# All nine 128-column blocks of a row transposed by VectorE, and every second rope piece handled by ScalarE and GpSimd

## The edit

VectorE turns all 9 blocks, and the whole row goes by DMA (288 KB in place of 224 KB per transfer); TensorE's transposes, their copies by ScalarE and the slowT buffers are gone. One of VectorE's two turns of a group now stands between the maxima of the long and the short rows. Rope pieces after the 13th alternate: every second one (on_pool) is copied out of PSUM by ScalarE into raw, and GpSimd multiplies it; the rest are multiplied by VectorE as before. The rope pieces use PSUM bank 4 in place of bank 7, are issued ahead of the short scores in place of behind them, and wait for their own bank's reader only. The rope table gets a third row, so that the products come in an order in which one GpSimd addition of 128x512 replaces a subtraction and an addition of 128x256. There are three zig buffers in place of four. Declarations of buffers and semaphores are left out of this diff in part.

```diff
@@ -75,7 +72,19 @@
 def rope_bank(e):
-    return 6 + e % 2 if e < LATER else 7
+    return 6 + e % 2 if e < LATER else 4
+
+
+def on_pool(e):
+    return e >= LATER and e % 2 == 0
+
+
+def pool_before(e):
+    return sum(on_pool(n) for n in range(e))
+
+
+def dve_before(e):
+    return e - pool_before(e)
 PAD = E // 2
@@ -148,12 +157,15 @@
...
+                sel_raw = sb("sel_raw", [P, ECH * P], f32, once)
             cT = sb("cT", [P, B * S], bf16, early)
         prob = [[sb(f"prob{s}{a}", [P, (QB + 1) * P], f32) for a in range(2)] for s in range(2)]
-        zig = [sb(f"zig{s}", [P, 4, 2, FAST, 32], f32) for s in range(RING4)]
-        fastT = [sb(f"fastT{s}", [P, 4, 2, FAST, 32], f32) for s in range(RING4)]
-        slowT = [sb(f"slowT{s}", [P, 2, SLOW, P], f32) for s in range(SLOTS)]
+        zig = [sb(f"zig{s}", [P, 4, 2, QB + 1, 32], f32) for s in range(ZIGS)]
+        fastT = [sb(f"fastT{s}", [P, 4, 2, QB + 1, 32], f32) for s in range(RING4)]
+        raw = sb("raw", [P, 2, 2, QW], f32)
         oT = [sb(f"oT{s}", [P, 2 * P], f32) for s in range(2)]
         scaled = [sb(f"scaled{s}", [P, 2, 2, P], f32) for s in range(2)]
@@ -176,6 +188,11 @@
             return [(r, kb) for r in (0, 2) for kb in range(blocks_of(k, r))]
+
+        def turns(e):
+
+            two = rope[:, 0:2, quarter(e)]
+            return bass.AP(two.tensor, two.offset, [two.ap[0], [S, 2], two.ap[1], two.ap[2]])
         def halves(bank, t):
@@ -239,7 +257,7 @@
                 if k >= RING4:
                     sp.wait_ge(pv_done, k - RING4 + 1)
                 for qi in range(4):
-                    sp.dma_start(fastT[s][:, qi], zig[s][32 * qi:32 * qi + 32]).then_inc(in_fast[s], 16)
+                    sp.dma_start(fastT[s][:, qi], zig[k % ZIGS][32 * qi:32 * qi + 32]).then_inc(in_fast[s], 16)
             sp.wait_ge(first_act, 11)
             for c in range(4):
@@ -352,7 +370,7 @@
                 tokens = bass.ds(n // QUADS * S + z % 4 * QW, QW)
                 for t in range(2):
                     to = ps[:, rope_bank(e), t * QW:(t + 1) * QW]
-                    w = 2 * (n % QUADS) + t
+                    w = 2 * (n % QUADS) + 1 - t
                     if z < 4:
                         last = nc.tensor.matmul(to, wqT[:, w, :], xT[:, tokens], start=True, stop=True)
                     else:
@@ -428,42 +446,24 @@
                 pe.wait_ge(max_done, 4 * k + 1)
                 scores(k, 2, 0)
-            def turn_slow(k):
-                pe.wait_ge(exp_done, 4 * k + 4)
-                if k:
-                    pe.wait_ge(slow_act, k)
-                else:
-                    pe.wait_ge(added, 2 * BLOCKS)
-                for a in range(2):
-                    for n in range(SLOW):
-                        at = FAST + n
-                        last = nc.tensor.transpose(ps[:, 4, (SLOW * a + n) * P:(SLOW * a + n + 1) * P],
-                                                   prob[k % 2][a][:, at * P:(at + 1) * P], ident[:])
-                last.then_inc(slow_pe, 1)
-
             def products(k):
                 s, first = k % RING4, QB * (unit_of(k) // QUADS)
-                pe.wait_ge(slow_act, k + 1)
                 pe.wait_ge(in_fast[s], SWAPS * (k // RING4 + 1))
                 if k == 0:
                     pe.wait_ge(in_latp, 64)
+                    pe.wait_ge(rope_dve, LATER)
                 if k:
                     pe.wait_ge(o_done, k)
                 for at, (r, kb) in enumerate(packed_blocks(k)):
                     for a in range(2):
                         to = ps[HD * a:HD * a + HD, 6, (r // 2) * P:(r // 2 + 1) * P]
-                        if at < FAST:
-                            values, probs = latp, fastT[s][:, :, a, at, :]
-                        else:
-                            values, probs = lat, slowT[k % SLOTS][:, a, at - FAST, :]
-                        last = nc.tensor.matmul(to, values[:, first + kb, :], probs, start=(at == 0),
-                                                stop=(at == QB))
+                        last = nc.tensor.matmul(to, latp[:, first + kb, :], fastT[s][:, :, a, at, :],
+                                                start=(at == 0), stop=(at == QB))
                 last.then_inc(pv_done, 1)
             def project(k):
                 m0 = unit_of(k) % QUADS * 2 + pair_of(k)
                 pe.wait_ge(o_done, k + 1)
-                pe.wait_ge(rope_dve, min(k + LAG + 1 + LATER, PIECES * UNITS))
                 if k:
                     pe.wait_ge(scaled_done, 4 * k)
                 for c in range(2):
@@ -512,15 +512,16 @@
                     long_scores(k + 1)
                 if k >= LAG + 1:
                     project(k - LAG - 1)
-                if 0 <= k < GRPS:
-                    turn_slow(k)
+                for e in pieces_at(k):
+                    if e == LATER:
+                        pe.wait_ge(added, 2 * BLOCKS)
+                    elif on_pool(e - 1):
+                        pe.wait_ge(rope_act, pool_before(e))
+                    else:
+                        pe.wait_ge(rope_dve, dve_before(e))
+                    rotary(e)
                 if k + 1 < GRPS:
                     short_scores(k + 1)
-                for e in pieces_at(k):
-                    if k >= LAG + 1:
-                        pe.wait_ge(scaled_done, 4 * (k - LAG - 1) + 2)
-                    pe.wait_ge(rope_dve, e)
-                    rotary(e)
                 if LAG <= k < GRPS + LAG:
                     products(k - LAG)
@@ -629,20 +630,22 @@
                 nc.scalar.activation(row, row, ACT.Exp, bias=negmax[:, col:col + 1], scale=-1.0,
                                      accum_out=den[:, col:col + 1]).then_inc(exp_done, 1)
-            def copy_slow(k):
-                act.wait_ge(slow_pe, k + 1)
-                if k >= SLOTS:
-                    act.wait_ge(pv_done, k - SLOTS + 1)
-                copy(slowT[k % SLOTS][:], ps[:, 4, :].rearrange("p (a c n) -> p a c n", a=2, c=SLOW)).then_inc(slow_act, 1)
+            def copy_rope(e):
+                act.wait_ge(rope_pe, e + 1)
+                if pool_before(e) >= 2:
+                    act.wait_ge(rope_pool, pool_before(e) - 1)
+                copy(raw[:, pool_before(e) % 2], ps[:, rope_bank(e), :].rearrange("p (t n) -> p t n", t=2)).then_inc(rope_act, 1)
             for k in range(-1, GRPS + LAG + 1):
                 if k >= LAG + 1:
                     scale_rows(k - LAG - 1)
                 if k + 1 < GRPS:
                     softmax_exp(k + 1, 0)
+                for e in pieces_at(k):
+                    if on_pool(e):
+                        copy_rope(e)
+                if k + 1 < GRPS:
                     softmax_exp(k + 1, 1)
-                if 0 <= k < GRPS:
-                    copy_slow(k)
                 if LAG <= k < GRPS + LAG:
                     copy_output(k - LAG)
                 if k + 1 < GRPS:
@@ -696,8 +699,7 @@
                 dve.wait_ge(rope_pe, e + 1)
                 halves_ = ps[:, rope_bank(e), :].rearrange("p (t n) -> p t n", t=2)
                 nc.vector.tensor_tensor(prod[:, e % 2], halves_.unsqueeze(2).broadcast_to([P, 2, 2, QW]),
-                                        rope[:, :, quarter(e)].unsqueeze(1).broadcast_to([P, 2, 2, QW]),
-                                        ALU.mult).then_inc(rope_dve, 1)
+                                        turns(e), ALU.mult).then_inc(rope_dve, 1)
             dve.wait_ge(first_act, 10)
@@ -816,10 +817,10 @@
             def turn_fast(k, a):
                 dve.wait_ge(exp_done, 4 * k + a + 3)
-                if k >= RING4:
-                    dve.wait_ge(in_fast[k % RING4], SWAPS * (k // RING4))
-                nc.vector.transpose(zig[k % RING4][:, :, a].rearrange("p c b n -> p b c n"),
-                                    prob[k % 2][a][:, 0:FAST * P].rearrange("p (b c n) -> p b c n", b=FAST, c=4))\
+                if k >= ZIGS:
+                    dve.wait_ge(in_fast[(k - ZIGS) % RING4], SWAPS * ((k - ZIGS) // RING4 + 1))
+                nc.vector.transpose(zig[k % ZIGS][:, :, a].rearrange("p c b n -> p b c n"),
+                                    prob[k % 2][a][:].rearrange("p (b c n) -> p b c n", b=QB + 1, c=4))\
                     .then_inc(zig_done, 1)
             for w in range(PASSES):
@@ -840,13 +841,15 @@
                 if 0 <= k and k + 1 < GRPS:
                     row_max(k + 1, 0)
                     row_max(k + 1, 1)
+                if k >= 0:
+                    turn_fast(k, 0)
                 if k + 1 < GRPS:
                     row_max(k + 1, 2)
                     row_max(k + 1, 3)
                 for e in pieces_at(k):
-                    turn(e)
+                    if not on_pool(e):
+                        turn(e)
                 if k >= 0:
-                    turn_fast(k, 0)
                     turn_fast(k, 1)
                     reciprocals(k)
@@ -872,17 +875,22 @@
             def rotate(e):
                 n, z = e // PIECES, e % PIECES
```

(43 more changed lines are left out.)

## What the kernel has to compute

```python
q = einsum('bsd,qd->bsq', xn, wq)                  # 16 heads x 64
kv_latent = einsum('bsd,ld->bsl', xn, w_kv_down)   # 64 wide
k = einsum('bsl,ql->bsq', kv_latent, w_k_up)
v = einsum('bsl,ql->bsq', kv_latent, w_v_up)
q = q * cos + rotate_half(q) * sin                 # rotate_half: [-second half, first half]
k = k * cos + rotate_half(k) * sin
scores = einsum('bhsd,bhtd->bhst', q, k) / sqrt(64) + causal
out = einsum('bhst,bhtd->bhsd', softmax(scores), v)
return einsum('bsq,dq->bsd', out, wo)
```

## The kernel as it stood

| | before |
|---|---|
| time, median of 3 runs | 548.92 us |
| span of the profiled execution | 551.2 us |
| TensorE busy (matmuls) | 514.3 us, 93% |
| TensorE weight loads | 363.5 us, 66% |
| VectorE busy | 445.0 us, 81% |
| ScalarE busy | 366.2 us, 66% |
| GpSimd busy | 194.3 us, 35% |
| q1, the DMA queue that carries fastT and qk | 81.49 MB, 61.3% of the 16 engines' span |
| zig to fastT | 256 transfers of 224.0 KB, 4.0 us each to landing |

### Profiler output for the unedited kernel

How to read it: one execution, slowest core, us unless ns; L and a number is a source line. 1 busy time by engine, 2 the same in 40 slices (tenths; PEclk the granted TensorE clock), 3 DMA queues, 4 the chain that set the end, 5 groups by cost and what they waited for, 6 DMA issues and landing times.

```text
span 551.2 us, 13026 instructions
## 1 busy us (share of the span) xinstructions
PE 514.3 (93%) x4651; PEld 363.5 (66%) x4658; DVE 445.0 (81%) x921; ACT 366.2 (66%) x972; POOL 194.3 (35%) x271
## 2 busy tenths in 40 slices
PE   3799999997799999999999999999999999999985
PEld 2657767764376776676667766676667676766764
DVE  5495735438899999999999998999999999988860
ACT  2365232235587777777878777777778778888873
POOL 2103502201244444444444444444444444332323
PEclk9689999999799999999999999999999999999999
DMA  9510000600677778777777877777878777788773
GB/s 276 149 39 2 0 1 0 153 1 5 142 182 181 177 193 197 176 182 186 191 171 179 191 198 178 173 174 177 212 186 190 187 175 191 193 207 218 161 182 101
DMA packets 55040, 83.76 MB, mean 152 GB/s; under 512 B 10544, under 2 KB 50368, under 8 KB 54848
## 3 DMA queue, kind: packets, MB, share of 16 engines
q1 hardware_dynamic: 52416, 81.49, 61.3%
q10 hardware_dynamic: 2560, 1.45, 0.9%
HBM read 5.84 MB, written 1.05 MB: 12 GB/s over the span
## 4 chain that ended last, share of the span: by engine, by line
PE 87%; issue 4%; DVE 4%; ACT 2%; DMA 1%; DVEq 0%; POOLq 0%; SPq 0%; POOL 0%; ACTq 0%
PE ps L411 28%; PE ps L459 25%; PE ps L357 6%; PE ps L487 5%; PE ps L440 5%; PE ps L505 5%; PE ps L472 4%; PE ps L359 2%; PE ps L327 1%; PE ps L360 1%; DMA acc<-x 1%; PE ps L373 1%; PE ps L489 1%; PE ps L392 1%; PE ps L332 1%
## 5 line engine op out<-in xcount | busy, mean ns | idle before, releaser
L808 DVE CUSTOM_DVE_ANT_0 prob<-ps,mask 128x1024 f32<-128x1024 f32 (+7 forms) x256 | 181.0, 754 | 32.2 <-PE ps L411 30.0
L629 ACT ACTIVATE prob<-prob,negmax 128x1024 f32<-128x1024 f32 (+7 forms) x256 | 196.3, 776 | 14.0 <-DVE negmax L808 14.0
L411 PE MATMUL ps<-qk 64*128 64x512 f32 (+3 forms) x768 | 161.0, 524 | 13.6 <-DVE negmax L808 12.7
L893 POOL TENSOR_TENSOR acc<-acc,scaled 128x256 f32<-128x256 f32 x128 | 93.4, 729 | 158.6 <-ACT scaled L532 153.5
L821 DVE STREAM_TRANSPOSE zig<-prob 128x896 f32<-128x896 f32 x128 | 134.0, 1085 | 0.0
L459 PE MATMUL ps<-fastT,latp 128*64 128x128 f32 x1792 | 112.0, 276 | 0.4 <-issue 0.4
L411 PEld LDWEIGHTS ps<-qk 64*128 64x128 f32 x768 | 63.8, 187 | 69.8 <-issue 40.8
L459 PEld LDWEIGHTS ps<-fastT,latp 128*64 128x64 f32 x1792 | 96.5, 137 | 17.2 <-issue 13.2
L884 POOL TENSOR_TENSOR roped<-prod 128x256 f32<-128x256 f32 x64 | 46.8, 730 | 152.6 <-DVE prod L698 152.6
L532 ACT ACTIVATE scaled<-ps,rden 128x128 f32<-128x128 f32 x256 | 73.0, 367 | 40.8 <-PE ps L472 40.8
L698 DVE TENSOR_TENSOR prod<-ps,rope 128x1024 f32<-128x1024 f32 x64 | 78.1, 1221 | 3.0 <-PE ps L357 1.6
(11 more groups left out here) (116 smaller groups left out, 437.4 us busy)
## 6 DMA issues: line engine op xcount, KB each, us to landing
fastT<-zig SPq DMA_DIRECT2D x256, 224.0 KB, 4.0
qk<-roped SPq DMA_DIRECT2D x112, 128.0 KB, 3.6
qk<-roped SPq DMA_DIRECT2D x8, 256.0 KB, 5.0
acc<-x SPq DMA_DIRECT2D x2, 512.0 KB, 5.5
rope<-c_rope SPq DMA_DIRECT2D x1, 1024.0 KB, 10.7
wq_raw<-wq ACTq DMA_DIRECT2D x1, 512.0 KB, 6.6
wo_raw<-wo ACTq DMA_DIRECT2D x1, 512.0 KB, 7.7
sel_raw<-c_sel SPq DMA_DIRECT2D x1, 512.0 KB, 7.1
```

Source lines behind the costliest of these rows:

```text
L411: mm = nc.tensor.matmul(to, qk[p][half, 0, rows], qk[p][half, 1, lo:hi], start=True, stop=True)
L629: nc.scalar.activation(row, row, ACT.Exp, bias=negmax[:, col:col + 1], scale=-1.0, accum_out=den[:, col:col + 1]).then_inc(exp_done, 1)
L808: nc.vector.tensor_tensor_reduce(row_sb(k, r), row_ps(k, r), mask[:, S - width:], -1.0, 3e38, ALU.add, ALU.min, accum_out=negmax[:, col:co ...
L893: nc.gpsimd.tensor_tensor(rows, rows, scaled[k % 2][:, a], ALU.add).then_inc(ad_done, 1)
```

## Timing with the edit

The kernel now needs 6.2% more time.

| | before | after |
|---|---|---|
| time, median | 549.06 us (548.21 to 552.15, 4 runs) | 585.06 us (581.0 to 589.03, 4 runs) |
| ratio to before | | 1.0617 (95% interval 1.0557 to 1.0677) |
| span of the profiled execution | 551.2 us | 579.2 us |
| one group, 200 to 500 us | 6.38 us | 6.90 us |
| bytes of the queue q1, 200 to 500 us | 55.54 MB | 62.84 MB |

The time of a group is 300 us divided by a quarter of the transfers from zig to fastT issued in them (188 before, 174 after; four make a group). 64 groups at 0.52 us more are 33 us; the two medians differ by 36 us, the two profiled executions by 28 us. The loss lies in the attention.

What follows compares the result with a forecast made beforehand. TensorE and VectorE were taken to share the bound, with DMA as third limit. A group falling from 6.5 to about 6.15 us, 64 times 0.35, saves 22 us: 549 to 527 us, 8 times in 10 between 516 and 543.

Steps and rivals of the forecast that it cites:

- The bound before: Attention before the change: TensorE and VectorE share the bound, busy 98.14 and 92.71 of 100 us, each waiting for the other.
- The work on the engines: Attention, per group after the change: TensorE about 5.6 us, VectorE about 6.0 us; GpSimd, 44% busy, has room.
- A turn of 1152 columns: VectorE's turn with two more blocks: from 1085 ns for 896 columns to about 1.37 us, 0.57 us more per group.
- GpSimd's multiply: Rope multiply of 128x1024 given to GpSimd every second group: about 2.9 us, from 728 ns for 256 columns.
- TensorE's remainder: TensorE's work per group without the transposes and the rope projection's wait for ScalarE's scaling: about 5.6 us.
- The DMA limit: Attention's transfers of blocks and heads: 1.44 MB per group at 242 GB/s, about 6.0 us, as much as VectorE.
- The way to the other side: DMA queues hold only about nine tenths of the rate, groups wait for fastT at 6.65 us: 558 us; slower, chance 0.11.

## Afterwards

### Why the prediction was wrong

The main cause: the change turns all nine blocks by VectorE, so the bytes that DMA carries per group rise from 1.18 MB to 1.445 MB, and the DMA queue, which the kernel before left some room, can't carry them in the time of a group. Over 300 us it carried 209 to 211 GB/s and no more, so a group takes 6.90 us where it took 6.38 us before. With the whole change in place and only the bytes cut back to 224 KB per transfer (part of the turned probabilities then stays old) the kernel took 532.0 us, against 585.06 us with all of them and 552.77 us for the kernel before beside it.

- **The bound before.** TensorE and VectorE were said to share it, each waiting for the other. Nearly right: the chain of waits of the kernel before lies 87% on TensorE and 4% on VectorE, so TensorE was the bound. With the bytes kept as before, the rest of the change, which frees TensorE, shortened a group from 6.38 to 6.00 us.
- **The work on the engines.** A turn of 1152 columns was put at 1.37 us and measured 1.37 us. GpSimd's multiply was put at 2.9 us and measured 2.37 us. TensorE's remainder was put at 5.6 us per group, where the terms that the prediction names add up to 5.7 (98% of 6.5 us, less 0.45 us, less 3.3 us by 15 groups); with the bytes held back it measured 5.64 us (281.9 us busy in 50 groups). A group was forecast at 6.15 us; there it took 6.00 us, VectorE being busy 290 of 300 us. This part of the sum held: 20.8 us were gained with the bytes held back (552.77 to 532.0 us), 22 us forecast.
- **The DMA limit, the step that failed.** The time of the transfers was reckoned from the rate divided by the DMA engines' busy share, 186 GB/s by 0.77, so 242 GB/s at a share of 1.00 and about 6.0 us per group. The share stayed below 1.00: over 300 us it was 0.88 in three kernels with 256 and 288 KB per transfer, at 209 to 211 GB/s, though blocks were waiting nearly all the time (the issuing engine waited for blocks 4.0 us of 300 in the changed kernel, 14.0 us with 256 KB). 1.445 MB at 209 GB/s are 6.9 us, 0.9 us more than the prediction had.
- **The way to the other side.** The prediction named it: queues that hold only nine tenths of that rate, 6.65 us per group, 558 us. The mechanism was the one that came; the rate was lower (209 GB/s in place of 218), and a group before took 6.38 us over 300 us of the trace, not the 6.5 us that the prediction took (its own count, 15 multiplies in 100 us, would be 6.67 us), so the loss per group was 0.52 us in place of 0.15 us. Being slower at all was given a chance of 0.11, where a limit that equals the bound of the engines on paper should have been taken as the likely end.
- **Where it shows.** Not at the blocks themselves, which have three groups of slack, but at the heads: their transfers stand in the same queue behind the blocks, and TensorE waited 28.0 us of 300 for them, where no wait for them shows before.
- **Rivals.** With all rope pieces multiplied by VectorE again the kernel took 586.2 us, so handing pieces to ScalarE and GpSimd makes no measurable difference while the queue sets the pace. The new program order was in the kernel that took 532.0 us, so it isn't what costs the time; nor are the three zig buffers in place of four, since VectorE never waited for a free one between 200 and 500 us. The granted clock of TensorE was 0.97 in that stretch, against 1.00 before and 1.00 with 224 KB per transfer, so its fall went with the added bytes.
- **What stays open.** Why these transfers stop at about 210 GB/s. By the code each of them reads only 32 of the 128 partitions of zig or roped. No run moved the same bytes with a transfer over all 128, so the limit is shown for transfers of this form and not for the DMA engines as such.

The Trainium skill, "DMA: Bandwidth & Descriptors", in its section "Issuing engines are not separate DMA queues", says that transfers started by ScalarE, SyncE or GpSimd run on the same 16 DMA engines and interleave. No run here decides it: with the heads moved to ScalarE's queue the mean rate was 200 GB/s, but SyncE waited 85.9 us of 300 for blocks there, so the DMA engines were not full there; the kernel took 600.6 us.

The Trainium skill, "DMA: Bandwidth & Descriptors", in its section "Where 436 GB/s comes from", puts the limit of transfers within SBUF at the fabric's 435 GB/s. The trace doesn't show that rate here: the transfers from zig to fastT and from roped to qk, all within SBUF and each from 32 partitions, stopped at 209 to 211 GB/s.

### What to carry to other kernels

When work is moved from an engine to a data path that DMA serves, add the bytes per step and divide them by a rate that the queue has been seen to hold, with transfers of the same form, when it had work all the time; the rate by the busy share promised more than came (242 GB/s on paper, 209 in fact). How much room is left can be read from the engine that issues the transfers: how long it waits for data. A second sign of a full queue is a wait for some other, small transfer that stands behind the large ones; moving that one to a busy engine's queue moved the hold-up into that engine (59.9 us of 300 on ScalarE).

### What the runs showed of the hardware that was not expected

- With transfers within SBUF that each read 32 partitions, in packets of about 2 KB, the 16 DMA engines held a mean busy share of 0.88 and 209 to 211 GB/s over 300 us, with the issuing engine hardly ever idle. This is a mean: the run with 256 KB reached 218 GB/s between 300 and 400 us, and slices of 2.5 us of the changed kernel reach 259 GB/s. What fills the other 0.12 wasn't tried.
- Larger packets brought no higher rate. Over 300 us the queue's share times 16 engines, divided by its packets, is 114 ns a packet before (55.54 MB in 32419 packets, 1713 bytes each) and 140 ns after (62.84 MB in 30122, 2086 bytes each): 15.0 and 14.9 GB/s for a busy engine, so in these means the time of a packet goes by its bytes.
- Issuing a transfer took the issuing engine longer the more bytes went through the queue: with the same instructions a fastT transfer took SyncE 670 ns with 224 KB, 880 ns with 256 KB and 1112 ns with 288 KB (medians), and ScalarE lost 59.9 us of 300 where it issued the heads. The mean rate alone doesn't set it: the kernel before, with another program order and 185 GB/s, took 802 ns.
- GpSimd's additions and multiplies of f32 lie on a straight line: 728 ns for 256 columns, 1275 ns for 512, 2374 ns for 1024, which is 2.14 ns a column and about 180 ns besides.
